# Four PSUM banks in turn for the first row block of a feed-forward layer, with its bank priming split in two

## The chip, the cores and the metric

The kernel runs on all 8 cores of one Trainium2 chip. Each core takes 2 of the 16 sequences and runs the same program; nothing is exchanged between cores. The metric is the device time of one execution, in microseconds, which is set by the slowest core.

## The reference, cut to what matters

Each of the 16 sequences has 4096 rows of 1024 numbers. A row is normalised, and then the output is the row, plus an attention term, plus a two-layer feed-forward network with ternary weights:

```python
xn = _layernorm(x, axis=-1)
# attention: only the row sums of the softmax are used, since out = einsum('bqk,bql->bql', A, V)
S_ = jnp.tril(Q K^T) / sqrt(1024);  A = softmax(S_);  out = rowsum(A) * V
# feed-forward
h   = gelu(xn @ ternary(W1).T + b1)       # 1024 -> 4096
out = h @ ternary(W2).T + b2              # 4096 -> 1024
x = x + attention + feed-forward
```

The change lies in the first layer of the feed-forward part, `h = gelu(xn @ ternary(W1).T + b1)`.

## The kernel before, in words

A core has 8192 rows, which it takes as 16 row blocks of 512 rows. Every engine has its own instruction stream, written out by hand, and semaphores order the streams. There are three stages one after the other on TensorE.

The first stage makes the queries and scores of all blocks (`query`, `score`, lines 1218 and 1231). ScalarE takes the exponential of each score tile (`term`, line 1036) and counts it in the semaphore `a_e`. The score tiles go round six PSUM banks in turn, `RING = (6, 7, 0, 1, 2, 3)`; banks 4 and 5 are free at the end of this stage. When the last score of a sequence is done, VectorE runs `final(b)`, a chain of small operations over the maxima and sums (lines 726 to 741). In its middle it hands the table `nm` to ScalarE, which exponentiates it once (line 1107) and hands it back.

The second stage is the first layer. Row block 0 of its order is computed plainly: 32 tiles of 128 features by 512 rows, each 8 matmuls of 512 columns into one bank (line 1330). ScalarE applies the gelu to a tile in one activation (line 1125) and counts it in `a_h`; TensorE counts finished tiles in `pe_h`. Before the change the tiles alternate between banks 4 and 5, so tile m waits until the gelu of tile m-2 is done:

```python
if m >= 2:
    t.wait_ge(a_h, m - 1)
```

While this runs, VectorE makes what the other blocks need: 24 sums of weights (line 821, semaphore `v_w1`), 4 sums of rows (line 827, `v_xs`), and 8 differences of weights in place (line 832, `v_df`), the u-th of which waits for 4(u+1) tiles, since it overwrites weights that the tiles read.

The 15 other row blocks use a fast product scheme with 7 half-size products in place of 8. They are cut into 120 rounds. A round R makes the products 1, 6, 2, 5, 7, 3, 4 (`pair`, line 1340; 8 matmuls of 256 columns each) in five banks: A (0 or 1), B (6 or 7), C (2 or 3), D (4), E (5). VectorE copies a partial result from one bank to another ("fork", line 836: A to B after product 1, B to C after product 6, B to D after product 7), and TensorE goes on adding into the copy. The product after a fork waits for it through `v_k`. The list `products` interleaves the rounds so that TensorE has other products to do while a fork runs; in round 0 there is nothing else yet between product 1 and product 6.

The forks of the first two rounds write banks 2, 3, 6 and 7, to which TensorE then adds. Before round 0 it "primes" these banks, with one matmul of 512 columns into each (line 1347), and signals `pe_p1`. Banks 2 and 3 are the last ones of the score ring, so it waits for all exponentials, `a_e >= tb(NG)`, ahead of that. VectorE's first fork waits for `pe_p1` and for all 32 gelus.

The third stage is the second layer with the value product of the attention (lines 1393, 1421, 1429), after which SyncE stores the rows.

SyncE's queue carries, during row block 0, four loads of ternary W2 parts (`w2q`, line 499) and then the stores of the gelu's results in four quarters (`hs`, line 518), each after 8 more gelus; between the third and the fourth it loads the rows of block 2, once all 32 tiles are done (line 510). The gelus of the fourth quarter (from m = 24) reuse the buffer of the first, so ScalarE waits for the first store (`d_hs[0]`). GpSimd's queue waits for the 8 differences of VectorE and then loads the value weights (line 620).

Of the kernel before, what the change touches and what calls it, by code (L numbers as in the profile page):

```python
# [17 lines left out]
FF = 4096  # L18
NJ = 8
NFT = 32  # L20
INV = 1.0 / 32.0
G = 8
NZ = 10
RING = (6, 7, 0, 1, 2, 3)


class Steps:
# [15 lines left out]
def build_program(nc, B, SEQ):  # L43
    NG = B * G
# [29 lines left out]
    def sb(name, shape, dt):  # L74
        return ctx.enter_context(nc.sbuf_tensor(name, shape, dt))

    def sem(name):
        return ctx.enter_context(nc.semaphore(name))
# [4 lines left out]
    w1s = sb("w1s", [128, NJ * FF], FP8)  # L83
# [10 lines left out]
    ident = sb("ident_sb", [128, 128], BF16)  # L94
# [73 lines left out]
    def bank(b, w=512):  # L168
        return ps[:, b * 512:b * 512 + w]
# [40 lines left out]
    pe_p1 = sem("pe_p1")  # L210
# [9 lines left out]
    a_e = sem("a_e")  # L220
    a_abs = sem("a_abs")
    a_f = sem("a_f")
    a_h = sem("a_h")
# [36 lines left out]
    def tb(n):  # L260
        b, g = divmod(n, G)
        return b * 4 * 36 + 2 * g * (g + 1)
# [17 lines left out]
    def ring(kind, n, k):  # L280
        return RING[turn[kind, n, k] % 6]

# [86 lines left out]
    def hc(i, v):  # L369
        c = 4 * i + v  # L370
        return xnt16[:, 0:4096] if c == 4 * NG - 1 else r1h[:, c % 3 * 4096:(c % 3 + 1) * 4096]


    def bsum(i, s):
        o = 8192 + i % 2 * 3072 + s * 1024
        return xnt16[:, o:o + 1024].rearrange("p (j c) -> p j c", j=4)

    def bq(i, k, h, t):
        return t[:, i % 2 * 4096:(i % 2 + 1) * 4096].rearrange("p (j c) -> p j c", j=NJ)[:, 4 * k:4 * k + 4, h * 256:(h + 1) * 256]
# [7 lines left out]
    def fbank(R, which):  # L387
        return {"A": R % 2, "C": 2 + R % 2, "D": 4, "E": 5, "B": 6 + R % 2}[which]
# [7 lines left out]
    def w1q(i, k):  # L396
        return w1s[:].rearrange("p (j f) -> p j f", j=NJ)[:, 4 * k:4 * k + 4, i * 2048:(i + 1) * 2048]

    def w1sum(s):
        return w1x[:, s * 8192:(s + 1) * 8192].rearrange("p (j f) -> p j f", j=4)  # L400
# [9 lines left out]
    def w2q(k, j):  # L410
        return w2qs[k, j].rearrange("p (f c) -> p f c", f=16)
# [5 lines left out]
    def h6(t):  # L417
        return t.rearrange("p (a k t i c) -> p a k t i c", a=2, k=2, t=4, i=2)
# [17 lines left out]
    def obank(P, which):  # L436
        return (0, 1, 2, 3, 6, 7)[(5 * P + "AEBCD".index(which)) % 6]
# [216 lines left out]
    def vector_prog(v):  # L654
# [179 lines left out]
        def fork(R, name, src, dst):  # L834
            v.wait_ge(pe_f, place[R, name])
            v.tensor_copy(bank(fbank(R, dst)), bank(fbank(R, src))).then_inc(v_k, 1)  # L836

        def shared(R, which):
            b = bank(fbank(R, which))
            v.tensor_tensor(b, b, esb[:, R % 2 * 512:(R % 2 + 1) * 512], ALU.add).then_inc(v_c, 1)  # L840

        for R in range(NR + 1):
            if R >= 1:
                if R >= 2:
                    v.wait_ge(a_g, 8 * (R - 2) + 6)
                fork(R - 1, 7, "B", "D")
            if R < NR:
                if R >= 2:
                    v.wait_ge(a_g, 8 * (R - 2) + 4)
                elif R == 0:  # L850
                    v.wait_ge(pe_p1, 1)
                    v.wait_ge(a_h, NFT)
                fork(R, 1, "A", "B")
            if R >= 1:
                v.wait_ge(a_s, R)
                shared(R - 1, "B")
                v.wait_ge(pe_f, place[R - 1, 3])
                shared(R - 1, "C")
            if R < NR:
                if R >= 2:  # L860
                    v.wait_ge(a_g, 8 * (R - 1))
                fork(R, 6, "B", "C")


# [152 lines left out]
    def scalar_prog(a):  # L1017
# [77 lines left out]
        for kind, n, k in takers:  # L1095
            if kind == "s":
# [7 lines left out]
                if n % G == G - 1 and k == terms(n) - 1:  # L1104
                    b = n // G
# [14 lines left out]
        for m in range(NFT):  # L1120
            f = m // 2 + 16 * (m % 2)
            a.wait_ge(pe_h, m + 1)
            if m == 24:
                a.wait_ge(d_hs[0], 16)
            a.activation(h6(hc(0, f % 16 // 4))[:, :, f // 16, f % 4], bank(4 + m % 2).rearrange("p (i a c) -> p a i c", i=2, a=2),
                         AF.Gelu, bias=b1l[:, f:f + 1]).then_inc(a_h, 1)

        def gelus(R):
# [63 lines left out]
    def tensor_prog(t):  # L1192
# [99 lines left out]
        for e in range(8):  # L1292
            for o in range(NJ):
                k = t.matmul(bank(2)[:, e:e + 1], wk[:, o * 1024 + e * 128:o * 1024 + (e + 1) * 128], bqb[:, o:o + 1],
                             start=o == 0, stop=o == NJ - 1)
        k.then_inc(pe_c, 1)
        for o in range(NJ):
            k = t.matmul(bank(3, 1), bkb[:, o * 128:(o + 1) * 128], bqb[:, o:o + 1], start=o == 0, stop=o == NJ - 1)
# [25 lines left out]
        t.wait_ge(a_xt, NT)  # L1324
        for m in range(NFT):
            f = m // 2 + 16 * (m % 2)
            if m >= 2:
                t.wait_ge(a_h, m - 1)
            for j in range(NJ):
                k = t.matmul(bank(4 + m % 2), w1s[:, j * FF + f * 128:j * FF + (f + 1) * 128],  # L1330
                             xnt[:, j * 512:(j + 1) * 512], start=j == 0, stop=j == NJ - 1)
            k.then_inc(pe_h, 1)

        def pair(R, which, w, x, fresh=False):

            u = R % 8
            for q in range(2):
                f = 2 * u + q
                for j in range(4):
                    k = t.matmul(bank(fbank(R, which))[:, q * 256:(q + 1) * 256], w[:, j, f * 128:(f + 1) * 128], x[:, j, :],  # L1340
                                 start=fresh and q == 0 and j == 0, stop=j == 3, skip_group_check=True)
            k.then_inc(pe_f, 1)


        t.wait_ge(a_e, tb(NG))
        for b in (2, 3, 6, 7):
            k = t.matmul(bank(b), ident[:], w1s[:, 0:512], start=True, stop=True)
        k.then_inc(pe_p1, 1)
        t.wait_ge(v_w1, 24)
        t.wait_ge(v_xs, 4)  # L1350
        for _, R, name in products:
            i, u = R // 8 + 1, R % 8
            if name == 1:
                if u == 0 and i > 1:
                    t.wait_ge(p_xs, 4 * (i - 1))
                if R >= 2:
                    t.wait_ge(a_g, 8 * (R - 2) + 2)
                pair(R, "A", w1q(0, 0), bq(i, 0, 0, xnt), True)
            elif name == 6:
                t.wait_ge(v_k, 3 * R + 1)  # L1360
                pair(R, "B", w1sum(1), bsum(i, 1))
            elif name == 2:
                pair(R, "A", w1q(0, 1), bq(i, 1, 0, xnt))
            elif name == 5:
                if R == 0:
                    t.wait_ge(a_h, NFT)
                else:
                    t.wait_ge(a_s, R)
                pair(R, "E", w1sum(0), bsum(i, 0), True)
            elif name == 7:  # L1370
                if i == 1:
                    t.wait_ge(v_df, u + 1)
                t.wait_ge(v_k, 3 * R + 2)
                pair(R, "B", w1q(1, 0), bq(i, 0, 1, xnt16))
            elif name == 3:
                pair(R, "C", w1sum(2), bq(i, 1, 1, xnt))
            else:
                t.wait_ge(v_k, 3 * R + 3)
                pair(R, "D", w1q(1, 1), bsum(i, 2))
# [55 lines left out]
        for P in range(2 * NG):  # L1435
            b = P % 2
# [29 lines left out]
            if P == 0:  # L1466
# [3 lines left out]
                for which in "BCD":  # L1470
                    k = t.matmul(bank(obank(0, which)), ident[:], w2q(1, 1)[:, 0, :], start=True, stop=True)
# [23 lines left out]
    blk.sync(sync_prog)  # L1495
    blk.gpsimd(pool_prog)
    blk.vector(vector_prog)
    blk.scalar(scalar_prog)
    blk.tensor(tensor_prog)
    ctx.close()  # L1500
    return nc
# [47 lines left out]
```

## Time and profile before

| | |
|---|---|
| Median of 3 runs | 2785.03 us |
| Lowest and highest of them | 2551.25 and 3048.09 us |
| The profiled execution | 2541.58 us |
| Span of its slowest core | 2540.0 us |
| TensorE busy in it | 2506.2 us (99%) |
| VectorE busy | 1569.0 us (62%) |
| ScalarE busy | 957.1 us (38%) |
| GpSimd busy | 427.5 us (17%) |

The span runs from the first to the last instruction of the slowest core, core 0; 1.58 us of the execution's time lie around it. All rows below are of core 0 unless they name another. PE is TensorE's matmul, PEld its weight load, DVE is VectorE, ACT is ScalarE, POOL is GpSimd, SP is SyncE. A matmul's shown duration includes its way through the pipeline, so a series of them is read by the distance of the starts, not by the duration of one.

### The profile page before, as it was taken

The numbers are of one execution on the slowest core, as the hardware profiler recorded it, in microseconds if no ns is written. First come the engines' busy times: TensorE is split into PE (matmuls) and PEld (weight loads), VectorE is DVE, ScalarE is ACT, GpSimd is POOL, SyncE is SP. The second block draws the span as 40 slices with busy tenths as digits, with TensorE's granted clock in tenths as the row PEclk, the third lists the DMA queues.
The fourth block names the chain that finished last, engine by engine and source line by source line (L and its number), as shares of the span: only waits on it lengthen the run. The fifth ranks groups of instructions, "written<-read, shape, count | busy, mean of one in ns | idle before, by whom it ended". The sixth has DMA issues, their size and how long they took to land.

```text
span 2540.0 us, 43942 instructions; the slowest of 8 cores (2535.0 to 2540.0 us)
## 1 busy us (share of the span) xinstructions
PE 2506.2 (99%) x15513; PEld 1492.0 (59%) x15595; DVE 1569.0 (62%) x2428; ACT 957.1 (38%) x2173; POOL 427.5 (17%) x327
## 2 busy tenths in 40 slices
PE   7999999999999999999999999999999999999999
PEld 3544444554444888888888887444444444444444
DVE  4655786678677555555555556766665666666663
ACT  3677666555444556555565554000000000000000
POOL 0011110001120455121121110111111111111110
PEclk9999999999999999999999999999999999999999
DMA  9566764443343422322232233355555554554453
GB/s 261 191 202 207 226 202 146 147 128 124 107 127 121 142 100 101 118 116 101 101 117 108 109 108 105 116 154 154 158 171 173 169 170 156 162 153 154 153 154 101
DMA packets 104374, 369.32 MB, mean 145 GB/s; under 512 B 11440, under 2 KB 27840, under 8 KB 90592
## 3 DMA queue, kind: packets, MB, share of 16 engines
q1 hardware_dynamic: 64448, 227.99, 26.3%
q0 software_dynamic: 21280, 73.50, 10.1%
q10 hardware_dynamic: 18432, 65.02, 8.4%
q8 instruction: 129, 2.11, 0.4%
q14 instruction: 85, 0.70, 0.1%
HBM read 251.09 MB, written 117.47 MB: 145 GB/s over the span
## 4 chain that ended last, share of the span: by engine, by line
PE 98%; DMA 1%; DVE 1%; issue 0%; ACTq 0%; ACT 0%; DVEq 0%
PE ps L1421 30%; PE ps L1340 29%; PE ps L1231 18%; PE ps L1218 9%; PE ps L1429 7%; PE ps L1330 2%; PE ps L1198 1%; PE ps L1240 1%; DMA w2s<-wkt 1%; PE ps L1393 0%; ACTq L1064 0%; PE ps L1235 0%; PE ps L1247 0%; DVE r L875 0%; ACT xnt L1059 0%
## 5 line engine op out<-in xcount | busy, mean ns | idle before, releaser
L1340 PE MATMUL ps<-xnt,w1s 128*128 128x256 bf16 (+1 forms) x3840 | 478.2, 273 | 0.1
L1231 PE MATMUL ps<-xnt,r 128*128 128x512 bf16 (+3 forms) x2252 | 466.0, 361 | 2.3
L836 DVE COPY ps<-ps 128x512 f32<-128x512 f32 x360 | 251.8, 700 | 339.2 <-PE ps L1340 335.1
L1151 ACT ACTIVATE r<-ps,b1l 128x256 f16<-128x256 f32 x944 | 369.1, 479 | 208.5 <-DVE ps L840 208.5
L1340 PEld LDWEIGHTS ps<-xnt,w1s 128*128 128x128 fp8e4 x3840 | 375.7, 98 | 44.0 <-issue 0.3
L1169 ACT ACTIVATE ps<-ps 128x512 f32<-128x512 f32 x96 | 55.9, 582 | 905.3 <-PE ps L1429 841.8
L1340 PE MATMUL ps<-xnt,w2s 128*128 128x256 f16 (+1 forms) x2880 | 373.2, 273 | 1.0 <-DVE ps L836 1.0
L1231 PEld LDWEIGHTS ps<-xnt,r 128*128 128x128 bf16 x2304 | 216.9, 98 | 221.9
L1340 PEld LDWEIGHTS ps<-xnt,w2s 128*128 128x128 fp8e4 x2880 | 281.7, 98 | 33.8 <-issue 1.2
L693 DVE TENSOR_REDUCE r<-ps 128x1 f32<-128x512 f32 (+3 forms) x288 | 183.7, 644 | 167.4 <-PE ps L1231 163.9
L1036 ACT ACTIVATE ps<-ps,r 128x512 f32<-128x512 f32 (+3 forms) x288 | 179.9, 625 | 156.2 <-DVE r L693 155.5
L1218 PE MATMUL ps<-xnt,r 128*128 128x512 bf16 x1002 | 223.8, 381 | 2.9 <-ACT xnt L1059 1.5
L633 POOL TENSOR_TENSOR xnt<-xnt 128x1024 f16<-128x1024 bf16 x56 | 118.8, 2121 | 466.9 <-DMA xnt<-xs 460.9
L1218 PEld LDWEIGHTS ps<-xnt,r 128*128 128x128 bf16 x1024 | 100.3, 98 | 122.1 <-issue 3.9
L840 DVE TENSOR_TENSOR ps<-ps,r 128x512 f32<-128x512 f32 x240 | 154.6, 690 | 0.0
L651 POOL TENSOR_TENSOR r<-r 128x1024 f32<-128x1024 f32 x32 | 77.7, 2430 | 441.0 <-DMA r<-x 373.0
L651 POOL TENSOR_TENSOR w2s<-w2s,r 128x1024 f32<-128x1024 f32 x30 | 72.8, 2425 | 388.9 <-DMA w2s<-x 388.9
L1046 ACT ACTIVATE r<-ps,csb 128x512 bf16<-128x512 f32 x128 | 87.4, 686 | 98.9 <-PE ps L1218 98.7
L1421 PE MATMUL ps<-r,xnt 128*128 128x512 fp8e4 x528 | 119.5, 379 | 0.0
L1421 PE MATMUL ps<-r 128*128 128x512 fp8e4 x528 | 119.5, 379 | 0.0
L1421 PE MATMUL ps<-xnt 128*128 128x512 fp8e4 x520 | 117.8, 379 | 0.0
L1421 PE MATMUL ps<-xnt,w2s 128*128 128x512 fp8e4 x512 | 115.7, 379 | 0.0
(151 smaller groups left out, 2771.2 us busy)
## 6 DMA issues: line engine op xcount, KB each, us to landing
hs<-r SPq DMA_DIRECT2D x60, 1024.0 KB, 4.2
r<-x SPq DMA_DIRECT2D x93, 512.0 KB, 5.7
xnt<-xs SPq DMA_DIRECT2D x30, 1024.0 KB, 6.3
w1s<-hs ACTq DMA_DIRECT2D x60, 512.0 KB, 9.2
r<-hs ACTq DMA_DIRECT2D x60, 512.0 KB, 8.0
w2s<-x SPq DMA_DIRECT2D x35, 512.0 KB, 5.0
w2s<-w1t POOLq DMA_DIRECT2D x32, 512.0 KB, 6.9
xs<-xnt SPq DMA_DIRECT2D x16, 1024.0 KB, 4.6
```

What stands on the lines that cost most here:

```text
L633: gp.tensor_tensor(out, a, b, ALU.subtract).then_inc(p_xs, 1)
L651: gp.tensor_tensor(xo[k % 4], xo[k % 4], b2b, ALU.add).then_inc(p_add, 1)
L693: v.reduce_max(nm[:, col:col + 1], bank(ring("s", n, k), w), axis=AX.X, negate=True).then_inc(v_mx, 1)
L836: v.tensor_copy(bank(fbank(R, dst)), bank(fbank(R, src))).then_inc(v_k, 1)
L840: v.tensor_tensor(b, b, esb[:, R % 2 * 512:(R % 2 + 1) * 512], ALU.add).then_inc(v_c, 1)
L1036: a.activation(src, src, AF.Exp, bias=nm[:, col:col + 1], accum_out=zc[:, col:col + 1]).then_inc(a_e, 1)
L1151: a.activation(h6(hc(i, u // 2))[:, :, g, t % 4, h], w, AF.Gelu, bias=b1l[:, t + 16 * g:t + 16 * g + 1]).then_inc(a_g, 1)
L1218: k = t.matmul(b, aw[:, j * 1024 + e * 128:j * 1024 + (e + 1) * 128], xnt[:, slot + j * 512:slot + (j + 1) * 512], start=j == 0, stop=j == ...
L1231: m = t.matmul(b, qt[:, o:o + 128], xnt[:, c * 4096 + j * 512:c * 4096 + j * 512 + w], start=j == 0, stop=j == NJ - 1)
L1340: k = t.matmul(bank(fbank(R, which))[:, q * 256:(q + 1) * 256], w[:, j, f * 128:(f + 1) * 128], x[:, j, :], start=fresh and q == 0 and j = ...
L1421: k = t.matmul(out, a(f), b[:, f, :], start=fresh and f == 0, stop=f == 15 and P < 2, skip_group_check=True)
L1429: k = t.matmul(out, va(j), vb(j), start=False, stop=j == 3, skip_group_check=True)
```

## The change

The tiles of row block 0 go round the banks 4, 5, 2, 3 instead of 4, 5. Tile m therefore waits for the gelu of tile m-4, and tile 2, the first to write bank 2, waits for all exponentials. The priming is cut in two: banks 6 and 7 before product 1 of round 0, banks 2 and 3 after it, ahead of product 6, behind a wait of TensorE for all 32 gelus. That wait stood before product 5. VectorE's first fork no longer waits for all gelus, and its second fork waits for the second priming.

```diff
+FIRST = (4, 5, 2, 3)
...
                 elif R == 0:
                     v.wait_ge(pe_p1, 1)
-                    v.wait_ge(a_h, NFT)
                 fork(R, 1, "A", "B")
...
+                elif R == 0:
+                    v.wait_ge(pe_p1, 2)
                 fork(R, 6, "B", "C")
...
-            a.activation(h6(hc(0, f % 16 // 4))[:, :, f // 16, f % 4], bank(4 + m % 2).rearrange("p (i a c) -> p a i c", i=2, a=2),
+            a.activation(h6(hc(0, f % 16 // 4))[:, :, f // 16, f % 4], bank(FIRST[m % 4]).rearrange("p (i a c) -> p a i c", i=2, a=2),
...
-            if m >= 2:
-                t.wait_ge(a_h, m - 1)
+            if m == 2:
+                t.wait_ge(a_e, tb(NG))
+            if m >= 4:
+                t.wait_ge(a_h, m - 3)
             for j in range(NJ):
-                k = t.matmul(bank(4 + m % 2), w1s[:, j * FF + f * 128:j * FF + (f + 1) * 128],
+                k = t.matmul(bank(FIRST[m % 4]), w1s[:, j * FF + f * 128:j * FF + (f + 1) * 128],
...
-        t.wait_ge(a_e, tb(NG))
-        for b in (2, 3, 6, 7):
-            k = t.matmul(bank(b), ident[:], w1s[:, 0:512], start=True, stop=True)
-        k.then_inc(pe_p1, 1)
+        def prime(banks):
+            for b in banks:
+                k = t.matmul(bank(b), ident[:], w1s[:, 0:512], start=True, stop=True)
+            k.then_inc(pe_p1, 1)
+
+        prime((6, 7))
...
             elif name == 6:
+                if R == 0:
+                    t.wait_ge(a_h, NFT)
+                    prime((2, 3))
                 t.wait_ge(v_k, 3 * R + 1)
...
             elif name == 5:
-                if R == 0:
-                    t.wait_ge(a_h, NFT)
-                else:
+                if R > 0:
                     t.wait_ge(a_s, R)
```

## Rows read from the trace of the kernel before

**Rows 1.** Spans and granted clock by core: two of the eight.

```profile
core 0: 2540.0 us, clock 0.998
...
core 2: 2535.0 us, clock 1.000
```

**Rows 2.** The page: busy time by engine, and TensorE's granted clock in 40 slices.

```profile
PE 2506.2 (99%) x15513; PEld 1492.0 (59%) x15595; DVE 1569.0 (62%) x2428; ACT 957.1 (38%) x2173; POOL 427.5 (17%) x327
...
PEclk9999999999999999999999999999999999999999
```

**Rows 3.** Waits of TensorE from 760 us on: total, times, longest.

```profile
PE ps L1330 <- ACT r L1125: 2.9, 1, 2.9
PE ps L1393 <- DVE r L884: 1.2, 1, 1.2
PE ps L1340 <- DVE ps L836: 1.0, 1, 1.0
```

**Rows 4.** The chain that ended last, 764 to 834 us: start, duration, what.

```profile
770.25 0.79 ACT ps L1036 x2
...
772.46 0.50 DVE r L733
...
773.53 1.28 ACT L1125
...
774.83 0.70 ACT r L1125
```

**Rows 5.** Timeline, 755 to 785 us: start, duration, instructions, idle before them.

```profile
769.19 3.62 PE L1330 MATMUL ps<-xnt,w1s 128*128 128x512 bf16 x15
...
770.83 0.19 ACT L1036 ACTIVATION_READ_ACCUMULATOR ps<-ps,r 128x1 f32 x1
...
774.83 1.26 ACT L1125 ACTIVATE r<-ps,b1l 128x512 f16<-128x512 f32 x2
...
775.66 9.66 PE L1330 MATMUL ps<-xnt,w1s 128*128 128x512 bf16 x43 [2.85 <-ACT r L1125]
...
777.64 0.69 ACT L1125 ACTIVATE r<-ps,b1l 128x512 f16<-128x512 f32 x1 [1.55 <-PE ps L1330]
...
779.37 0.69 ACT L1125 ACTIVATE r<-ps,b1l 128x512 f16<-128x512 f32 x1 [1.04 <-PE ps L1330]
```

**Rows 6.** Timeline, 812 to 850 us: the end of block 0, round 0.

```profile
827.46 1.03 PE L1347 MATMUL ps<-w1s,ident_sb 128*128 128x512 fp8e4 x4
...
827.72 0.69 ACT L1125 ACTIVATE r<-ps,b1l 128x512 f16<-128x512 f32 x1 [1.04 <-PE ps L1330]
827.73 1.23 DVE L832 TENSOR_TENSOR w1s<-w1s 128x1024 fp8e4<-128x1024 fp8e4 x1 [5.68 <-PE ps L1330]
...
828.32 1.04 PE L1340 MATMUL ps<-xnt,w1s 128*128 128x256 bf16 x8
...
829.46 0.70 DVE L836 COPY ps<-ps 128x512 f32<-128x512 f32 x1 [0.51 <-PE ps L1340]
...
830.31 1.03 PE L1340 MATMUL ps<-xnt,w2s 128*128 128x256 f16 x8 [0.95 <-DVE ps L836]
```

**Rows 7.** Timeline of VectorE, 800 to 835 us: the first differences.

```profile
809.06 6.89 DVE L832 TENSOR_TENSOR w1s<-w1s 128x1024 fp8e4<-128x1024 fp8e4 x6
```

**Rows 8.** SyncE's queue from 765 us, and landing of the stores to hs.

```profile
778.39 11.70 SPq L499 DMA_DIRECT2D r<-w2d  x3
790.19 24.80 SPq L518 DMA_DIRECT2D hs<-r  x3
...
DMA to landing us min/median/max: 3.8/6.6/10.1
```

**Rows 9.** Busy time in stretches: block 0, then the rounds.

```profile
775.70:800.00 24.30, 24.20 (x111) 11.00 (x114) 22.95 (x21) 9.32 (x14) 0.00 (x0) 1.00 0.79 218
...
870.00:1567.00 697.00, 696.92 (x6368) 622.83 (x6367) 377.41 (x578) 412.73 (x1026) 158.52 (x78) 1.00 0.28 106
```

**Rows 10.** Busy time in an early stretch (columns: as in rows 9).

```profile
58.00:60.00 2.00, 1.84 (x5) 0.73 (x5) 2.00 (x5) 0.00 (x0) 0.00 (x0) 0.50 1.07 260
```

## The prediction

> **What bounds the kernel now.** I read the cores first [rows 1]: the slowest is core 0 at 2540.0 us, the fastest shown 2535.0 us, all near full clock. The same program thus spreads over 5 us by itself, which is worth keeping in mind for an edit of a few microseconds. The page [rows 2] has TensorE busy for 2506.2 of 2540.0 us. With an engine at 99% only its own work or its few pauses can give time, so the next view is the list of its waits. From 760 us to the end there are three [rows 3]: 2.9 us before a tile of block 0 for a gelu, 1.2 us in the second layer, 1.0 us before a product for a fork. The change aims at the first and the third. The stretches [rows 9] show TensorE without a pause in the rounds, 696.92 of 697.00 us: whatever reaches the rounds earlier ends them earlier.
>
> **The first pause: why it is there.** The timeline [rows 5] has the tiles 0 and 1 starting at 769.19 and the next matmul at 775.66. The pace of block 0 comes from its 30 later tiles: from 775.66 [rows 5] to the first priming matmul at 827.46 [rows 6] is 51.80 us for 240 matmuls, 0.2158 us each, 1.727 us a tile. Two tiles are issued in 3.45 us, so tile 2 could have started at 772.64; it came 3.02 us later (the listed 2.85 us counts from the end of the last matmul, not from where the next could have been issued). The chain [rows 4] tells what it waited for: ScalarE's last exponential from 770.25 to 771.04, then VectorE's chain of small operations up to 772.96, ScalarE's exponential of that table, a table load of 1.28 us at 773.53, and the first gelu from 774.83 to 775.53. None of this hangs on TensorE, so it stays where it is.
>
> **What the four banks do to it.** Tile 2 now waits for the last exponential alone. Its last part, the read of the accumulator, ends at 771.02 [rows 5], 1.62 us before tile 2 is due at 772.64: no wait. Tile 3 follows. Tile 4 is due at 769.19 + 4 x 1.727 = 776.10 and waits for gelu 0. That gelu released TensorE at 775.66 in the trace, 0.44 us before it is needed: no wait, but this is the thinnest cover here. If it fails, only the lack is paid, since the release at 775.66 is fixed. Tile 5 is due at 777.82, gelu 1 is done at 776.09 (the pair is 1.26 us from 774.83). Gelu 2 now runs right behind it, to about 776.78, and tile 6 is due at 779.55. A gelu takes 0.69 us against 1.727 us a tile [rows 5], so ScalarE catches up and the wait doesn't come back. Block 0 ends issuing at 769.19 + 32 x 1.727 = 824.44 instead of 827.46: **3.02 us**.
>
> **What could be late in block 0.** Everything that another engine does by its own time keeps that time, and has 3 us less cover. VectorE's sums are over when its differences begin at 809.06 [rows 7]; round 0 needs them at about 824.9, so 15.8 us of cover. The last two differences wait for tiles and move with them. SyncE's queue is busy with the W2 loads from 778.39 for 11.70 us [rows 8], so the first store of gelus goes out at 790.19 although the gelus are ready: it doesn't move. It lands within 10.1 us, the longest of the four, by 800.3; the gelu of tile 24 that needs it comes at about 769.19 + 25 x 1.727 + 0.3 = 812.7. GpSimd's six loads wait for the differences and move with them, as do the row load behind the 32nd tile and the later stores. None of these is at a price above nothing; if the store did fail its date, ScalarE would be late by that much and TensorE two tiles (3.45 us) of cover later. I take nothing.
>
> **The priming.** Four matmuls cost 828.32 - 827.46 = 0.86 us between block 0 and product 1 [rows 6]. Two remain there: 0.43 us. The other two go behind product 1, where TensorE stood for 0.95 us until the fork was done [rows 6]. Step by step from the end of block 0 at T = 824.44: priming to 824.87, product 1 to 825.91 (its 1.04 us), fork 0.10 us behind its end as before (829.46 against 829.36), at 826.01. VectorE must also be free: its last difference starts 0.27 us behind T and takes 1.23 us, until 825.94, so 0.07 us of cover. The fork takes 0.70 us and product 6 starts 0.15 us behind it, at 826.86 instead of 830.31, which is 3.45 us earlier. Between, TensorE waits for the 32nd gelu, from 0.26 to 0.95 us behind T, so done at 825.39, before product 1 has been issued (825.73). Behind that wait stand the two priming matmuls, product 6 and all later products; they are issued until 826.16 and leave 0.7 us to 826.86. So the new wait and the moved matmuls are hidden under the fork, and would cost at most the 0.43 us if the fork were not there. VectorE's second fork waits for the second priming, which is over before product 6 begins, and its first fork loses a wait that was already fulfilled (gelu done at 828.41, fork at 829.46). What is left of the second pause is about half of 0.95 us. The term is 0.43 us, its bounds are 0 (VectorE not free, or the priming not hidden) and 0.86.
>
> **The sum.** 3.02 + 0.43 = 3.45 us. The bounds are 3.02 - 0.44 + 0 = 2.6 us (as much lost at tile 4 as its cover is wide, nothing from the priming) and 3.02 + 0.86 = 3.9 us. All of it lies on the chain that sets the end, and beyond 830 us there are two pauses of 1.2 and 1.0 us in 1700 us, both between engines that move together with TensorE, so nothing takes it back. The profiled execution, 2541.58 us with the 1.58 us around its span, would take 2538.1 us. The three timed runs are far from one another, 2551.25 to 3048.09 us, and their median of 2785.03 us is 243 us above the profiled execution; nothing in this change bears on that. I make the forecast for an execution like the lowest run, 2551.25 - 3.45 = **2547.8 us**, 0.14% less than before. A measurement of this kernel tells a change from none at about 2%, so the forecast is: no change that shows.
>
> **The clock, a rule against.** TensorE's granted clock is 1.00, the 2.4 GHz level, before, in and behind the pause, also with two banks in turn [rows 9]. The Trainium skill, "TensorE: Matmul & The Clock Gate", section "A second HAM failure mode: psum-queue depth-cycling", tells of a kernel with 512-column bf16 matmuls whose cycling through banks let the clock swing between its two levels through small pauses. By that rule block 0 could be run partly at the low level, and the sum would be the loss of rival 3 instead of a gain; by the row it isn't, and there will be fewer pauses than before.
>
> **The rivals.**
> 1. Only the pause goes, not the priming: VectorE is 0.07 us later than I count, or the two matmuls behind product 1 delay product 6. For it speaks how thin the 0.07 us is; it gives 2551.25 - 3.02 = 2548.2 us. Chance 0.12.
> 2. The change doesn't do what it says: tile 2 or tile 4 stops as before, because the exponentials or the first gelu come late, or the first store holds gelu 24. Against it speak 1.62, 0.44 and 12.4 us of cover. It gives about 2551.25 - 0.43 = 2550.8 us. Chance 0.05.
> 3. Slower: the block runs at the 1.2 GHz level. Early in the trace there is a stretch granted 0.50, where five 512-column matmuls fill 1.84 us [rows 10], about 0.42 us or twice the pace. If all 256 matmuls of block 0 ran so, it would cost 256 x 0.216 = 55 us, less 3.45: 2603 us, 2.0% slower. It decides from the point where more than 16 matmuls (3.45 / 0.216) run at the low level. Against it: a pause of 2.85 us was there before, and the clock stayed at 1.00 through it. Chance 0.02.
> 4. The time is drawn from runs like the two upper ones of before, whatever the kernel: the point is then off, the difference to a like run of before isn't. That is not a mechanism of the change.
>
> **How the numbers follow.** My forecast has 0.81 of the chance, rivals 1 to 3 have 0.19; all but rival 3 are within 2%. Bounds of the sum give 2547.3 to 2548.7, the 5 us between cores and the profiled execution, 9.7 us under the lowest run, widen the likeliest case's own range to 2535 to 2556. The range must also hold a median like that shown, 2785 us, and the loss of rival 3's beginning above it; I set 2535 to 2800. Within 2%: 0.94. Faster by over 2%: 0.03, as no pause of that size exists after the start; slower by over 2%: 0.03, rival 3 and what I don't see.
>
> **What would show it.** In the profile after: no wait of TensorE before line 1330's third tile, the first gelus back to back, then 1.04 us of idle before each; the chain crossing from the last score to the rounds on TensorE alone; two priming matmuls before and two behind product 1; product 6 some 57.7 us behind the first matmul of block 0 (826.86 - 769.19), where it was 61.1; the wait for the fork about 0.5 us; the first store of gelus still 10 to 20 us ahead of gelu 24. Wrong would be: a pause at tile 4, a granted clock under 1.00 in block 0, a wait of VectorE or TensorE in the rounds that wasn't there.

## The result, and the profile after

| | before | after |
|---|---|---|
| Median of 19 runs each | 2550.56 us | 2545.22 us |
| Lowest | 2547.21 us | 2542.71 us |
| Profiled execution | 2541.58 us | 2544.51 us |
| Ratio after / before | | 0.9981, 95% interval 0.9975 to 0.9988 |

The kernel is 0.19% shorter, about 4.8 us with an interval of 3.1 to 6.4 us, in runs taken side by side. The forecast was 3.45 us. A few runs of either kernel lie far above the others; where their cores are recorded, those of one die have a clearly lower granted clock, and such runs are left out of the ratio.

The spans of the two profiled executions can't be compared to this precision, and the first view says why: two groups of cores, of which 4 to 7 have a granted clock a little lower than at [rows 1].

```profile
core 0: 2533.7 us, clock 0.998
...
core 4: 2542.7 us, clock 0.995
```

Cores 4 to 7 lose it before block 0 starts (first tile at 775.56 us on core 4, 767.71 on core 0), in a stretch that the change doesn't touch. So I compare stretches between two instructions of one core.

The waits of TensorE on core 4 of the changed kernel, from 760 us on (total, times, longest), against [rows 3]:

```profile
PE ps L1400 <- DVE r L886: 1.0, 1, 1.0
PE ps L1344 <- DVE ps L837: 0.5, 1, 0.5
```

The 2.9 us before a tile are gone from the list and the wait for the first fork is 0.5 in place of 1.0. The line numbers have moved: 1344 is the product of a round, 1334 the tile of block 0, 1351 the priming.

The start of block 0 on core 0, from the timeline, against [rows 4, 5]:

```profile
767.71 7.50 PE L1334 MATMUL ps<-xnt,w1s 128*128 128x512 bf16 x34
...
769.35 0.19 ACT L1038 ACTIVATION_READ_ACCUMULATOR ps<-ps,r 128x1 f32 x1
...
772.05 1.28 ACT L1127 ACT_TABLE_LOAD   x1
...
773.35 1.84 ACT L1127 ACTIVATE r<-ps,b1l 128x512 f16<-128x512 f32 x3
```

TensorE runs on through the tiles while VectorE and ScalarE do the same chain at the same distance: the first gelu starts 5.64 us behind the first tile, as before (774.83 - 769.19). Three gelus stand back to back in this window, which ends at 775 us, and a fourth follows at once. The stretch of block 0 as a whole has no idle time, 55.00 busy of 55.00 us at full clock:

```profile
767.70:822.70 55.00, 55.00 (x256) 24.95 (x255) 43.29 (x45) 23.51 (x35) 0.00 (x0) 1.00 0.44 135
```

And round 0 on core 0, against [rows 6]:

```profile
822.96 0.59 PE L1351 MATMUL ps<-w1s,ident_sb 128*128 128x512 fp8e4 x2
...
823.22 0.69 ACT L1127 ACTIVATE r<-ps,b1l 128x512 f16<-128x512 f32 x1 [1.04 <-PE ps L1334]
823.23 1.23 DVE L833 TENSOR_TENSOR w1s<-w1s 128x1024 fp8e4<-128x1024 fp8e4 x1 [5.68 <-PE ps L1334]
823.39 1.04 PE L1344 MATMUL ps<-xnt,w1s 128*128 128x256 bf16 x8
...
824.26 0.59 PE L1351 MATMUL ps<-w1s,ident_sb 128*128 128x512 fp8e4 x2
824.53 0.70 DVE L837 COPY ps<-ps 128x512 f32<-128x512 f32 x1
...
825.38 1.03 PE L1344 MATMUL ps<-xnt,w2s 128*128 128x256 f16 x8 [0.52 <-DVE ps L837]
```

Two priming matmuls stand before product 1, two behind it, under the fork. VectorE's difference ends at 824.46 and the fork starts at 824.53: the 0.07 us of cover held. From the first tile to product 6 it is 825.38 - 767.71 = 57.67 us; before it was 61.12. The same 57.67 or 57.68 stand on all eight cores, and 61.11 or 61.12 on all eight cores of before. That is 3.45 us, the forecast to a hundredth. SyncE's first store of gelus goes out 787.80 - 767.71 = 20.1 us behind the first tile (21.0 before, [rows 8]), and nothing waited for it.

So the stretch explains 3.45 of the 4.8 us that the ratio gives. The interval allows both, but a surplus on the same side turned up in every later comparison of a kernel without the 2.9 us pause, so its cause was looked for.

### The profile page after: what moved, and what is told of

It reads as the page before. It is cut to its first block, busy times and chain, and to the rows that moved or that the text cites. A ratio compares the mean times of both kernels' runs of the same rounds, so it can differ in the third digit from the quotient of the medians.

```text
span 2542.7 us, 43940 instructions; the slowest of 8 cores (2531.7 to 2542.7 us)
## 1 busy us (share of the span) xinstructions
PE 2512.6 (99%) x15513; PEld 1491.9 (59%) x15595; DVE 1566.5 (62%) x2428; ACT 957.1 (38%) x2173; POOL 428.5 (17%) x327
## 4 chain that ended last, share of the span: by engine, by line
PE 98%; DMA 1%; DVE 0%; issue 0%; ACTq 0%; ACT 0%; DVEq 0%
PE ps L1428 30%; PE ps L1344 29%; PE ps L1233 18%; PE ps L1220 9%; PE ps L1436 7%; PE ps L1334 2%; PE ps L1200 1%; PE ps L1242 1%; DMA w2s<-wkt 1%; PE ps L1400 0%; ACTq L1066 0%; PE ps L1237 0%; PE ps L1249 0%; DVE r L877 0%; ACT xnt L1061 0%
```

## The experiments

All were timed against runs of the kernel before on the same chip. "To product 6" is the distance from the first tile of block 0 to product 6 of round 0 in the profile, the middle value of eight cores; "clock fell" counts the cores on which TensorE's granted clock fell to half in it (told below).

| kernel | ratio to before, 95% interval | to product 6, us | clock fell |
|---|---|---|---|
| before (its first profile) | | 61.12 | 0 of 8 |
| the change | 0.9981, 0.9975 to 0.9988 | 57.67 | 0 of 8 |
| after_again | 0.9981, 0.9971 to 0.9990 | 57.68 | 0 of 8 |
| banks_only | 0.9986, 0.9976 to 0.9996 | 59.20 | 0 of 8 |
| split_only | 0.9999, 0.9990 to 1.0008 | 60.68 | 1 of 8 |
| three_banks | 0.9989, 0.9977 to 1.0000 | 58.96 | 0 of 8 |
| pad16 | 0.9992, 0.9983 to 1.0001 | 61.13 | 0 of 8 |
| gelu_late | 0.9989, 0.9979 to 0.9999 | 59.58 | 0 of 8 |
| tile31_filler | 0.9980, 0.9970 to 0.9989 | 56.99 | 0 of 8 |
| before_again | 0.9999, 0.9991 to 1.0008 | 62.50 | 5 of 8 |
| pad16_again | 0.9995, 0.9983 to 1.0007 | 61.13 | 0 of 8 |
| two_late3 | 1.0010, 0.9999 to 1.0021 | 65.07 | 8 of 8 |
| four_late4 | 0.9992, 0.9981 to 1.0003 | 60.36 | 2 of 8 |
| four_late6 | 1.0006, 0.9996 to 1.0016 | 64.33 | 8 of 8 |

### The change again: after_again

No edit. Expected:

> The changed kernel once more, beside the kernel before on the same chip. My theory: 3.45 us shorter, all of it between the first matmul of block 0 and product 6 of round 0 (57.7 us apart on every core, 61.1 before). Rival: the larger gap of the first timing (0.9981 of the time before, 4.8 us) is real and some 1.4 us more come from elsewhere, in the stage before or behind; then a stretch outside of these 57.7 us is shorter by that on every core. By my theory the stretches before and behind differ only as much as the cores do among themselves.

The stretch is 57.68 us and the ratio the same 0.9981 in another session. The surplus is about 1.4 us there too: the mean time of the compared executions is 4.9 us lower. No stretch in front of block 0 or behind round 0 was shorter on every core. What the rival said of the ratio held, what it said of the place did not.

### The two halves alone: banks_only and split_only

```diff
-        prime((6, 7))
+        t.wait_ge(a_h, NFT)
+        prime((2, 3, 6, 7))
...
-                if R == 0:
-                    t.wait_ge(a_h, NFT)
-                    prime((2, 3))
```

> Four banks as in the change, but all four banks are primed ahead of product 1, which now needs all 32 gelus first. My theory: block 0 is 3.0 us shorter as in the change, but the priming can't start before the last gelu is done (0.95 us behind the last tile), so TensorE stands about 1.1 us there; product 6 comes about 58.8 us behind the first matmul of block 0, so 2.3 us are won, not 3.45. Rival (the two halves add up, each worth its own term): 58.1 us, 3.0 us won.

On core 0 (timeline of TensorE):

```profile
823.43 1.02 PE L1349 MATMUL ps<-w1s,ident_sb 128*128 128x512 fp8e4 x4 [0.93 <-ACT r L1125]
824.29 1.04 PE L1342 MATMUL ps<-xnt,w1s 128*128 128x256 bf16 x8
826.28 1.03 PE L1342 MATMUL ps<-xnt,w2s 128*128 128x256 f16 x8 [0.95 <-DVE ps L837]
```

Here both pauses stand in full, one for the last gelu and the old one for the fork. It is 59.20 and not the 58.8 that I expected, because I had thought of banks 6 and 7 as primed ahead of the wait, and in this kernel all four stand behind it. The point holds: the gain is 1.92 us, not 3.02. With four banks the priming of 2 and 3 depends on the last gelu, and only the split hides that. In the change the split is worth 1.5 us; alone it is worth 0.44:

```diff
-FIRST = (4, 5, 2, 3)
+FIRST = (4, 5, 4, 5)
...
-            if m == 2:
-                t.wait_ge(a_e, tb(NG))
-            if m >= 4:
-                t.wait_ge(a_h, m - 3)
+            if m >= 2:
+                t.wait_ge(a_h, m - 1)
...
+        t.wait_ge(a_e, tb(NG))
         prime((6, 7))
```

> Two banks as before, with the priming split as in the change. My theory: the pause of 2.9 us before tile 2 is back, and product 6 comes 60.7 us behind the first matmul of block 0, 0.43 us earlier than before (61.1); the whole time is 0.4 us less, which the timing can't tell from none. Rival (the split carries the part of the gain that I can't account for): 1 us or more less than before, by the timed ratio.

60.68 against 61.12 us: 0.44 us, the term as forecast. The ratio, 0.9999, shows no surplus, so the split doesn't carry it. But one core, 6, came to 62.37 us, and its cause comes further down.

### Three banks

`FIRST = (4, 5, 2)`, the tile m waits for gelu m-3.

> The tiles of block 0 go round three banks (4, 5, 2), priming as in the change. My theory: tile 3 is due 5.2 us behind the first matmul and waits for gelu 0, which releases TensorE at 6.5 us: a pause of 1.2 to 1.3 us in place of none with four banks and 3.0 with two; product 6 comes at 58.9 to 59.0 us, 2.2 us won. Rival (the banks matter by the overlap of each tile with its gelu, not by the wait for the first gelu): no pause at tile 3, a steady gain per tile, so three banks give all of it.

On core 0:

```profile
767.02 5.34 PE L1334 MATMUL ps<-xnt,w1s 128*128 128x512 bf16 x24
773.48 6.85 PE L1334 MATMUL ps<-xnt,w1s 128*128 128x512 bf16 x31 [1.12 <-ACT r L1127]
```

Three tiles, then a pause until the first gelu at 6.46 us behind the start, the same distance as in [rows 5] (775.66 - 769.19 = 6.47). Two banks pause 3.02 us, three 1.29 (58.96 - 57.67), four none. What the banks bridge is one fixed wait, and nothing per tile.

### Does a microsecond there reach the end? pad16

```diff
+        for _ in range(16):
+            t.matmul(bank(6), ident[:], w1s[:, 0:512], start=True, stop=True)
         prime((6, 7))
```

> The change with 16 extra matmuls of 512 columns into bank 6 ahead of the first priming; they compute nothing that is used. My theory: each microsecond that round 0 starts earlier or later is one at the end; 16 x 0.216 = 3.45 us more than the change, product 6 at 61.1 us, the time of the kernel before. Rival (part of the gain is taken back or doubled later): the end moves by clearly less or more than 3.45 us.

The stretch is 61.13 us, the length of before, but the kernel was still timed 1.75 us under it in the mean (0.9992). After_again was 4.9 us under it, so the 3.45 us of extra work cost 3.15 us, the same within the noise (3.6 us in the spans averaged over the cores). So the shift reaches the end, and what is left over is a surplus without any gain in the stretch. That is what made it a matter of its own.

### The cover of tile 4: gelu_late

```diff
+            for _ in range(3 if m == 0 else 0):
+                own.mark(a.activation(h6(hc(0, 0))[:, :, 0, 0], bank(4).rearrange("p (i a c) -> p a i c", i=2, a=2),
+                                      AF.Gelu, bias=b1l[:, 0:1]))
+                own.settle()
```

> The change, with gelu 0 computed four times over, so that the first release comes about 2.1 to 2.3 us later. My theory: the cover of tile 4 is 0.44 us; TensorE pauses for 1.7 to 1.9 us before tile 4 and nowhere else, product 6 comes at 59.4 to 59.6 us, the time is 1.7 to 1.9 us over that of the change. Rival (more slack than counted, the wait is on something else): no pause, 57.7 us.

On core 0:

```profile
764.52 7.07 PE L1338 MATMUL ps<-xnt,w1s 128*128 128x512 bf16 x31
773.33 6.85 PE L1338 MATMUL ps<-xnt,w1s 128*128 128x512 bf16 x30 [1.74 <-ACT r L1131]
```

One pause at tile 4, none elsewhere, 59.58 us: 1.91 us lost. The three extra gelus cost 8.81 - 6.47 = 2.34 us up to the release, and 2.34 - 1.91 = 0.43 is the cover, forecast at 0.44.

### The rest of the second pause: tile31_filler

```diff
             elif name == 6:
                 if R == 0:
-                    t.wait_ge(a_h, NFT)
+                    first_tile(NFT - 1)
+                    t.wait_ge(a_h, NFT - 1)
                     prime((2, 3))
...
             elif name == 5:
-                if R > 0:
+                if R == 0:
+                    t.wait_ge(a_h, NFT)
+                else:
                     t.wait_ge(a_s, R)
...
                 fork(R, 1, "A", "B")
+                if R == 0:
+                    difference(7)
```

(`first_tile(31)` writes bank 5; the loop before makes tiles 0 to 30, and VectorE's differences 0 to 6.)

> The change, with the last tile of block 0 moved between product 1 of round 0 and the second priming, so that TensorE works while VectorE makes the first fork; that tile goes to bank 5, and VectorE makes its last difference behind the fork. My theory: the remaining pause of 0.5 us ahead of product 6 is gone and nothing new waits, 57.1 to 57.2 us from the first matmul of block 0 to product 6; the time is 0.5 us under that of the change, at the edge of what the timing tells. Rival: VectorE's difference now stands before the second fork and delays product 7, so that a pause of up to 0.5 us comes back there.

On core 0:

```profile
819.07 1.04 PE L1355 MATMUL ps<-xnt,w1s 128*128 128x256 bf16 x8
...
820.16 1.67 PE L1342 MATMUL ps<-xnt,w1s 128*128 128x512 bf16 x7
820.21 0.70 DVE L840 COPY ps<-ps 128x512 f32<-128x512 f32 x1 [5.26 <-PE ps L1355]
...
821.67 0.59 PE L1362 MATMUL ps<-w1s,ident_sb 128*128 128x512 fp8e4 x2
...
822.10 1.04 PE L1355 MATMUL ps<-xnt,w2s 128*128 128x256 f16 x8
```

TensorE has no wait left from 760 to 1500 us. 56.99 us is the bare issue time: 260 matmuls of 512 columns at 0.2158 us and 8 of half the size, 56.1 + 0.9. The gain over the change is 0.68 us, more than the 0.5 that I took from the listed idle: that counts from the end of the last matmul's pipeline, the issue had stopped 0.17 us before. The best kernel of the study at 0.9980, though the timing can't tell it from the change.

### Where the surplus is: before_again and pad16_again

> The kernel before, timed against itself in the way the others were. The timings so far show the four-bank kernels 1 to 2 us lower against the kernel before than their stretches in the profiles account for. If that surplus is a bias of the comparison (the kernel before always taken as the reference), it shows here too: 1 us or more under itself. If it belongs to the four-bank kernels, this one is within 0.5 us of itself. I expect the second.

> The change with 16 extra matmuls once more, on the same chip as the kernel before timed against itself. By the stretches of its profile it equals the kernel before from the first matmul of block 0 to the end. Theory that the surplus is chance (a coin of about 1.5 us per core that the slowest of eight cores collects): within 1 us of the kernel before this time. Theory that it belongs to the four-bank kernels: 1.5 to 2 us under it again.

The ratio of the kernel before to itself is 0.9999 and shows no bias, though its interval, 0.9991 to 1.0008, is 2 us wide to either side. pad16_again has 0.9995, in the mean 1.3 us under it, between the two theories; the ratio alone decides nothing. The profile of before_again does. On five of its eight cores product 6 comes 62.5 to 62.8 us behind the first tile, on three 61.1. Core 0, timeline of TensorE and then busy time in short stretches (the last three numbers are the granted clock, the DMA share and GB/s):

```profile
768.45 3.62 PE L1330 MATMUL ps<-xnt,w1s 128*128 128x512 bf16 x15
774.92 15.35 PE L1330 MATMUL ps<-xnt,w1s 128*128 128x512 bf16 x63 [2.85 <-ACT r L1125]
```

```profile
774.90:776.00 1.10, 1.08 (x3) 0.42 (x4) 1.10 (x2) 0.45 (x1) 0.00 (x0) 0.50 0.02 2
776.00:778.00 2.00, 2.00 (x6) 0.69 (x5) 1.79 (x3) 0.00 (x0) 0.00 (x0) 0.57 0.12 15
778.00:780.00 2.00, 2.00 (x11) 0.92 (x10) 1.97 (x2) 0.69 (x2) 0.00 (x0) 1.00 0.17 41
```

The pause is the same 2.85 us, but behind it the granted clock is 0.50: TensorE works at 1.2 GHz until about 778, and six matmuls fill 2.00 us where the last row has eleven. Block 0 is 1.5 us longer for it. On core 3 of the same execution, behind the same pause of 2.85 us, the clock stays at 1.00:

```profile
771.30:772.40 1.10, 1.07 (x5) 0.51 (x6) 1.10 (x2) 0.46 (x1) 0.00 (x0) 1.00 0.01 2
```

Over the three profiles of kernels with the 2.9 us pause (before, before_again, split_only) the clock fell on 0, 5 and 1 cores: 6 of 24, at 1.4 to 1.7 us each. In the eight profiles with a listed pause of 1.7 us or less it fell on 0 of 64.

The Trainium skill has the mechanism, in "TensorE: Matmul & The Clock Gate", section "What's actually happening": an activity monitor lets the clock through at half rate when TensorE has been idle and at full rate when it has been busy. The 0.50 at 774.9 us agrees.

### Is it the pause? two_late3, four_late4, four_late6

The edit is that of gelu_late, with 3 extra gelus in the kernel before and 4 or 6 in the changed one.

> The kernel before, with gelu 0 computed four times over, so that the pause of TensorE before tile 2 grows from 3.0 to about 5.4 us. In earlier profiles of two-bank kernels the granted clock fell to half just behind that pause on 6 of 24 cores, for about 3 us, at 1.5 to 1.7 us each; on none of 64 cores with three or four banks, whose pauses were 0 to 1.9 us. My theory (the pause brings the fall): it falls on most or all cores here, block 0 takes 60.4 us where it doesn't and 62 or more where it does, and the time is 3 to 5 us over the kernel before. Rival (the fall has nothing to do with the pause, it is chance of these executions): on 1 to 3 of 8 cores, as before, and 2.4 us over the kernel before.

> The change, with gelu 0 computed five times over, so that four banks have a pause of about 2.7 us before tile 4. My theory: the granted clock falls by the length of the pause, not by the number of banks; at 2.7 us it is near the 3.0 us of the kernel before, so it may fall on none or on a few of the 8 cores; block 0 takes 57.7 to 57.8 us elsewhere. Rival (the fall belongs to the two banks): on none here and on none with the longer pause either.

> The change, with gelu 0 computed seven times over, so that four banks have a pause of about 4.3 us before tile 4. My theory: the granted clock falls behind the pause on most or all of the 8 cores; block 0 takes 59.3 us plus 1.5 to 2 where it falls. Rival (the fall belongs to two banks in turn, not to the pause): 59.3 us on all cores and a granted clock of 1.00.

| kernel | banks | listed pause, us | clock fell on | cost where it fell, us |
|---|---|---|---|---|
| gelu_late | 4 | 1.7 | 0 of 8 | |
| four_late4 | 4 | 2.5 | 2 of 8 | 1.5, 1.7 |
| before, before_again, split_only | 2 | 2.9 | 6 of 24 | 1.4 to 1.7 |
| four_late6 | 4 | 4.1 | 8 of 8 | 1.7 to 2.6 |
| two_late3 | 2 | 5.2 | 8 of 8 | 1.5 to 2.0 |

Core 1 of four_late6 shows it with four banks:

```profile
779.12 11.18 PE L1338 MATMUL ps<-xnt,w1s 128*128 128x512 bf16 x39 [4.08 <-ACT r L1131]
```

```profile
778.90:782.00 3.10, 2.88 (x7) 1.02 (x8) 2.89 (x3) 1.81 (x4) 0.00 (x0) 0.50 1.06 294
```

The longer the pause, the more often the clock falls, with two banks and with four. The rivals, chance and "it belongs to the two banks", are out. In the last two kernels no core is spared, so the distance without a fall is worked out: an extra gelu is 2.34 / 3 = 0.78 us by gelu_late, which makes 57.67 + 6 x 0.78 - 0.43 = 61.92 us for four_late6 and 61.12 + 2.34 = 63.46 us for two_late3. (The same sum for four_late4 gives 60.36, and its six spared cores have 60.35 or 60.36.) two_late3 was timed 2.8 us over the kernel before in the mean, less than the low end of 3 us that I gave. Averaged over the cores its spans are 3.7 us longer, about what 2.34 + 1.7 - 0.4 = 3.6 us gives: the longer pause, its falls, less those that its reference has too. That the slowest core gains less because the slowest core of the kernel before has often had a fall already is argued, not measured.

The expectations of these three give the length of block 0 alone, to the first priming matmul. It was 57.93 or 57.94 us on the six spared cores of four_late4 (57.7 to 57.8 expected), 62.08 to 62.62 us in two_late3 (62 or more expected), and 61.18 to 62.10 us in four_late6, where 59.3 plus 1.5 to 2 was expected: on five of its cores a fall cost more than I had allowed.

## Why the prediction was right, and what it lacked

The measured time lies in the range, and the working of the stretch holds almost to the hundredth:

- The first pause. Forecast 3.02 us; block 0 and its priming show 3.02 (split_only to the change, 60.68 - 57.67 = 3.01).
- The cover of tile 4. Forecast 0.44, measured 0.43 by lengthening the wait. Rival 2 is out.
- The priming. Forecast 0.43, measured 0.44 alone. VectorE's 0.07 us of cover held; rival 1 is out. I had not seen that the two halves depend on each other: the banks without the split give 1.9 and not 3.0 us.
- Nothing late in block 0, nothing taken back later: no wait in the profile after that wasn't there before, and 16 extra matmuls at that place come out again at the end.
- No change that shows at 2%: measured 0.19%, which only the many runs side by side tell from none.

The step that was too small is the sum, where the pause was priced at its own length: "3.02 + 0.43 = 3.45 us". A pause of this length also lets TensorE's clock fall behind it on one core in four, for 1.5 us, and removing it removes that. In the mean over the cores it is 6/24 x 1.5 = 0.4 us, which makes 3.8. The spans, averaged over cores and executions, say the same (us less than the kernel before):

| kernel | to product 6 in the profile | span, averaged |
|---|---|---|
| after_again | 3.45 | 4.0 |
| banks_only | 1.92 | 2.4 |
| three_banks | 2.16 | 2.2 |
| gelu_late | 1.54 | 2.0 |
| tile31_filler | 4.13 | 4.7 |
| pad16 | 0.0 | 0.4 |
| pad16_again | 0.0 | 0.2 |
| split_only (keeps the pause) | 0.44 | 0.4 |

The seven kernels without the 2.9 us pause are 0.4 us better than their stretch in the mean, and split_only is not. One such average is uncertain by some 0.3 us, as before_again shows against its own reference. The stretch behind product 6, which the profiles have 0.2 us shorter in the mean without the pause, may have a share in it.

The metric takes the slowest of eight cores, and a core that has lost 1.5 us is the slowest more often than another: there the averaged gap of after_again is 4.8 us, and the surplus of the seven kernels is 0.7 to 1.8 us. An estimate from the executions of pad16 and pad16_again: 1.5 us more on each core, with a chance of one in four, makes the slowest core 0.6 us longer in the mean. So the falls explain the surplus of the average core and about half of that of the slowest. The rest is open, since no kernel keeps the pause and is spared the fall.

Rival 3 had the right mechanism in the wrong place. It put the low clock on the side of the change, by bank cycling, and spoke against itself with "a pause of 2.85 us was there before, and the clock stayed at 1.00 through it". That was true of all eight cores of the one profile I had, and of three of eight in the next. With three or four banks in turn and no pause over 1.7 us the clock stayed up in the profiles of 64 cores, so bank cycling alone did not bring it down here. The rule on bank cycling of the Trainium skill, "TensorE: Matmul & The Clock Gate", section "A second HAM failure mode: psum-queue depth-cycling", which I set against the change, did not come in; the one on idleness, from the section "What's actually happening" of the same page of the Trainium skill, spoke for the change. The price of 0.42 us for a matmul at the low level does not follow from [rows 10] (1.84 / 5 = 0.37), but the trace of before_again has their starts 0.43 us apart. And of the two pauses that the sum puts beyond 830 us only the one of 1.2 us lies there; that of 1.0 us ends at 830.31 and is the wait for the first fork itself [rows 6]. Nothing in the sum hung on it.

The point of 2547.8 us lies between the two medians. It started from the lowest run shown, and later ones of the same session had 2547 to 2551 us; the upper end of 2800 us was there only for a median like the one first shown and wasn't needed.

## What to carry to other kernels

Price a pause of TensorE at its length plus the clock that may fall behind it, and look at several cores and more than one execution for that, since one profile can show none. When a pause comes from a fixed chain on other engines, count how many tiles' worth of banks bridge it: each bank is worth one tile until the pause is covered, and nothing more after that. When buffers taken for this have a next user, follow the new dependence there; here the freed pause would have come back by a third, had the priming not been moved under the fork.

## What the runs showed of the hardware that I had not expected

- Behind a pause of 2.5 us TensorE's clock fell to 1.2 GHz on 2 of 8 cores, behind 2.9 us on 6 of 24, behind 4.1 and 5.2 us on all 16; behind 1.7 us or less on 0 of 64. It cost 1.4 to 2.6 us each time.
- Whether the clock falls behind a pause of 2.5 to 2.9 us differs from core to core and from one execution to the next, and the slowest of eight cores collects such events. The wait of 1.2 us in the second layer [rows 3] also differs by core: in the profile of the kernel before it is there, at 1.0 to 1.3 us, on cores 0 to 4 and 6 and missing on 5 and 7.
- In the kernels where the clock does not fall, the distance from the first tile to product 6 repeats to 0.02 us over the eight cores and over two executions each of the change and of pad16, where the ratio of whole executions, with some ten of a kernel, keeps an interval of about 2 us to either side.
